# DRAM order of the last layer's q and k, and the wait ahead of its k loads

## What was changed

The channels of q and k of the last layer are ordered by half (even or odd head), dimension and duo instead of dimension and head; the weights, the rotary angles and the head mask follow. The duos of one stack row then lie next to each other in DRAM, and a load is written as two-dimensional, rows by one run. The stores of k and of q count on two semaphores: the first key loads wait for the k stores and the q loads behind them for the q stores. The order of q and k loads changes with it: k of both maps, then q of both maps. The second layer (`a.causal`) keeps its order.

```diff
-            for c in range(NCH) if a.causal else (0,):
-                if chunk in (None, c):
-                    engine.wait_ge(s(f"{a.name}_st{c}"), 16 * len(PAIR_RUNS) * (2 if a.causal else ROPE_UNITS))
+            for c, units in enumerate((2, 2) if a.causal else (2 * NCH, 2)):
+                if which in (None, c):
+                    engine.wait_ge(s(f"{a.name}_st{c}"), 16 * len(PAIR_RUNS) * units)
...
+            def rows_of(dram, half, lo, hi):
+                if a.causal:
+                    return dram.rearrange("j (d n two) t -> two (j d) n t", two=HALVES, d=HD)[half][:, lo:hi, :]
+                return dram.rearrange("j (two d n) t -> two j d n t", two=HALVES, d=HD)[half][:, :, lo:hi, :].rearrange(
+                    "j d n t -> j d (n t)")
...
+            def load_k(m, lo, hi, tokens, name):
+                at = m * (HEADS // HALVES)
+                for half in range(HALVES):
+                    rows = slice(HALF * half, HALF * half + ROWS)
+                    dst = ks[rows, at + lo:at + hi, tokens]
+                    sp.dma_start(dst if a.causal else dst.rearrange("p n t -> p (n t)"),
+                                 rows_of(kd[m][:, :, tokens], half, lo, hi)).then_inc(s(name), 16)
...
-                stores_done(sp, a)
+                stores_done(sp, a, 0)
                 for m in range(a.maps):
-                    load(m, 0, DUOS, 0, slice(0, SEQ), f"a3_ld{m}")
+                    load_k(m, 0, DUOS, slice(0, SEQ), f"a3_ld{m}")
+                stores_done(sp, a, 1)
+                for m in range(a.maps):
+                    load_q(m, 0, DUOS, 0, f"a3_ld{m}")
                 maxima_transfers(sp, a, 0)
...
+    def by_half(m):
+        return m.reshape(-1, HEADS // HALVES, HALVES, HD, C).transpose(0, 2, 3, 1, 4).reshape(-1, C)
...
-        "w3": cat([by_dim(a("L3_attn_W_qkv")[:4 * C]).T, ...
+        "w3": cat([by_half(a("L3_attn_W_qkv")[:4 * C]).T, ...
```

More of the change, by code:

```diff
@@ L418, in loaded, with stores_done @@
             return [("a3_ld0", 64)] if i == 0 else [("a3_ld1", 64)] if i == 1 else [("a3_ld2", 128)]
-        def stores_done(engine, a, chunk=None):
-            for c in range(NCH) if a.causal else (0,):
-                if chunk in (None, c):
-                    engine.wait_ge(s(f"{a.name}_st{c}"), 16 * len(PAIR_RUNS) * (2 if a.causal else ROPE_UNITS))
+        def stores_done(engine, a, which=None):
+            for c, units in enumerate((2, 2) if a.causal else (2 * NCH, 2)):
+                if which in (None, c):
+                    engine.wait_ge(s(f"{a.name}_st{c}"), 16 * len(PAIR_RUNS) * units)
         def attention_transfers(sp, a, qd, kd):
@@ L436, in store @@
                 first = 1 if is_q and not a.causal else 0
+                name = f"{n}_st{unit // 2 if a.causal else int(is_q)}"
+                dst = (qd if is_q else kd)[m, :, :, at:at + width]
                 sp.wait_ge(s("att_parts"), a.after("parts") + unit + 1)
@@ L439, in store, with load_q @@
                     if is_q:
-                        dst, src = qd, ring[:, q_part:q_part + blocks, first:first + width]
+                        src = ring[:, q_part:q_part + blocks, first:first + width]
                     else:
[L442 to L446, removed]
+                        src = ring[:, k_part:k_part + 1, 0:width].to_broadcast([P, blocks, width])
+                    sp.dma_start(dst[j:j + blocks].rearrange("j r t -> r j t"), src).then_inc(s(name), 16)
+            def rows_of(dram, half, lo, hi):
[3 more added lines that the diff above has]
+                    "j d n t -> j d (n t)")
+            def load_q(m, lo, hi, qc, name):
                 at = m * (HEADS // HALVES)
@@ L450, in load @@
                     rows = slice(HALF * half, HALF * half + ROWS)
[L451 to L456, removed]
+                    dst = q_stack(a, qc)[rows, at + lo:at + hi, :]
+                    sp.dma_start(dst if a.causal else dst.rearrange("p n t -> p (n t)"),
+                                 rows_of(qd[m][:, :, qc * a.qwidth:(qc + 1) * a.qwidth], half, lo, hi)).then_inc(s(name), 16)
+            def load_k(m, lo, hi, tokens, name):
[3 more added lines that the diff above has]
+                    dst = ks[rows, at + lo:at + hi, tokens]
+                    sp.dma_start(dst if a.causal else dst.rearrange("p n t -> p (n t)"),
+                                 rows_of(kd[m][:, :, tokens], half, lo, hi)).then_inc(s(name), 16)
+            def load(m, lo, hi, qc, tokens, name):
+                load_q(m, lo, hi, qc, name)
+                load_k(m, lo, hi, tokens, name)
             if a.causal:
@@ L1792 @@
                    a("L2_ffn_W2").transpose(2, 0, 1).reshape(C, -1), down(a("L2_ffn_W3").transpose(0, 2, 1).reshape(-1, C))]),
-        "w3": cat([by_dim(a("L3_attn_W_qkv")[:4 * C]).T, a("L3_attn_W_qkv")[4 * C:].T, down(a("L3_attn_W_proj").T),
+        "w3": cat([by_half(a("L3_attn_W_qkv")[:4 * C]).T, a("L3_attn_W_qkv")[4 * C:].T, down(a("L3_attn_W_proj").T),
                    a("L3_ffn_W_r").T, a("L3_ffn_W_k").T, a("L3_ffn_W_v").T]),
@@ L1803 @@
     inv = (1.0 / np.float32(10000.0) ** (np.arange(0, 2 * HD, 2, dtype=np.float32) / np.float32(2 * HD))).astype(np.float32)
-    angle = np.repeat(np.arange(SEQ, dtype=np.float32)[None, :] * inv[:, None], HEADS, axis=0)
+    angle = np.tile(np.repeat(np.arange(SEQ, dtype=np.float32)[None, :] * inv[:, None], HEADS // HALVES, axis=0), (HALVES, 1))
     cos, sin = np.cos(angle).astype(np.float32), np.sin(angle).astype(np.float32)
@@ L1829 @@
     shared["vpad"] = vpad.reshape(P, 2, -1)
-    shared["headmask"] = np.tile(np.eye(HEADS, 32, dtype=np.float32), (HD, 1))
+    headmask = np.eye(HEADS, 32, dtype=np.float32).reshape(HEADS // HALVES, HALVES, 1, 32)
+    shared["headmask"] = np.ascontiguousarray(headmask.transpose(1, 2, 0, 3).repeat(HD, axis=1)).reshape(P, 32)
     shared["featmask"] = np.tile(np.repeat(np.eye(32, HEADS, dtype=np.float32), 2 * HD, axis=1), (2, 1))
```

## The program it belongs to

```python
q, k = rope(heads(x @ W_q)), rope(heads(x @ W_k))       # 2 maps x 16 heads x 8 dimensions
a = softmax(q @ k.T * hd ** -0.5)                       # per map and head
lam = exp(sum(lq1 * lk1)) - exp(sum(lq2 * lk2)) + LAMBDA_INIT
out = (a[0] - lam * a[1]) @ v
```

## Where the time went without the edit

| | before |
|---|---|
| time, median of 3 runs | 637.6 us (636.56 to 637.7) |
| the profiled execution's own time | 638.56 us |
| its span on the slowest core, core 6 | 636.8 us |
| spans of the other cores | 620.2 to 636.2 us |
| TensorE busy | 477.7 us (75%) |
| VectorE busy | 388.4 us (61%) |
| ScalarE busy | 242.1 us (38%) |
| DMA, share of 16 engines (main queue) | 23.5%, 34.81 MB |
| share of the chain that ended last: TensorE, VectorE, DMA | 49%, 20%, 10% |

### One profiled run, no edit

How to read it: one execution, slowest core, us unless ns; L and a number is a source line. 1 busy time by engine, 2 the same in 40 slices (tenths; PEclk the granted TensorE clock), 3 DMA queues, 4 the chain that set the end, 5 groups by cost and what they waited for, 6 DMA issues and landing times.

```text
span 636.8 us, 8675 instructions; the slowest of 8 cores (620.2 to 636.8 us)
## 1 busy us (share of the span) xinstructions
PE 477.7 (75%) x3380; PEld 226.8 (36%) x3380; DVE 388.4 (61%) x785; ACT 242.1 (38%) x362; POOL 58.1 (9%) x100
## 2 busy tenths in 40 slices
PE   2832757668975399999999699999855363999984
PEld 2421423346433144433344454444322121333332
DVE  4899474653345388777841455545597653999703
ACT  3520332230012025557777322222132212888861
POOL 1022101110010000000000100000041000010100
PEclk9966579656676568889999979999975675999996
DMA  8400001912306750000000727000008275000000
GB/s 228 112 1 0 1 0 24 241 84 50 87 0 162 171 66 3 2 3 2 2 3 3 165 68 211 1 1 0 17 1 247 62 113 74 2 3 2 2 3 8
DMA packets 23791, 35.37 MB, mean 56 GB/s; under 512 B 2734, under 2 KB 16758, under 8 KB 23470
## 3 DMA queue, kind: packets, MB, share of 16 engines
q1 hardware_dynamic: 23750, 34.81, 23.5%
HBM read 27.39 MB, written 7.27 MB: 54 GB/s over the span
## 4 chain that ended last, share of the span: by engine, by line
PE 49%; DVE 20%; DMA 10%; issue 8%; ACT 6%; SPq 4%; POOL 2%; POOLq 0%; ACTq 0%; DVEq 0%
PE ps L681 9%; PE ps L663 5%; PE ps L918 4%; PE ps L927 4%; PE ps L929 4%; PE ps L638 4%; DVE mcol L1256 4%; ACT work L1078 4%; DMA ks<-kd 4%; DMA kd<-work 2%; DVE stats L1317 2%; DVE xn L1328 2%; PE ps L693 2%; PE ps L622 2%; DMA work<-gates 2%
## 5 line engine op out<-in xcount | busy, mean ns | idle before, releaser
L1256 DVE TENSOR_REDUCE mcol<-ps 128x2 f32<-128x1024 f32 (+3 forms) x160 | 164.2, 1062 | 55.2 <-PE ps L622 29.2
L1078 ACT ACTIVATE work<-ps 128x1024 f32<-128x1024 f32 (+3 forms) x160 | 141.5, 897 | 95.9 <-PE ps L663 47.2
L681 PE MATMUL ps<-work 128*32 128x256 f32 (+2 forms) x1216 | 93.2, 381 | 4.6 <-ACT xn L1060 4.3
L638 PE MATMUL ps<-ks,qs 48*128 48x512 bf16 (+4 forms) x320 | 62.9, 399 | 28.0 <-DMA ks<-kd 16.5
L663 PE MATMUL ps<-qs,ks 51*128 51x256 bf16 (+2 forms) x448 | 60.2, 313 | 9.5 <-DMA qs<-mpart 7.5
L1730 POOL TENSOR_TENSOR rstd<-var,mhalf 128x4 f32<-128x4 f32 (+1 forms) x21 | 21.7, 1034 | 271.6 <-DVE var L1323 225.5
L721 PE MATMUL ps<-ident,xn 128*128 128x128 f32 x72 | 19.9, 434 | 30.0 <-DVE xn L1328 29.2
L1596 DVE TENSOR_TENSOR work<-work,ps 128x512 f32<-128x512 f32 x32 | 21.9, 686 | 32.6 <-PE ps L929 29.4
L663 PEld LDWEIGHTS ps<-qs,ks 51*128 51x128 bf16 (+1 forms) x448 | 16.8, 95 | 69.0 <-issue 42.9
L1200 ACT ACTIVATE work<-ps 128x512 f32<-128x512 f32 x32 | 18.9, 597 | 59.1 <-PE ps L927 59.0
L622 PE MATMUL ps<-half 64*128 64x128 bf16 x512 | 39.7, 243 | 0.0
(11 more groups left out here) (256 smaller groups left out, 638.8 us busy)
## 6 DMA issues: line engine op xcount, KB each, us to landing
work<-gates SPq DMA_DIRECT2D x22, 256.0 KB, 9.7
work<-in_vpad SPq DMA_DIRECT2D x2, 2048.0 KB, 17.3
w<-in_w SPq DMA_DIRECT2D x1, 3072.0 KB, 24.8
kd<-work SPq DMA_DIRECT2D x6, 384.0 KB, 3.2
ks<-kd SPq DMA_DIRECT2D x4, 576.0 KB, 13.8
kd<-work SPq DMA_DIRECT2D x6, 256.0 KB, 3.5
work<-in_wmod SPq DMA_DIRECT2D x1, 1152.0 KB
work<-in_rope SPq DMA_DIRECT2D x1, 1024.0 KB, 6.6
```

The costliest lines, as they stand in the source:

```text
L638: last = pe.matmul(ps[:, 2 * a.buffer[use] + half, 0:keys], q_stack(a, qt // a.otiles)[rows, at, qt % a.otiles * P:(qt % a.otiles + 1) * P ...
L681: last = pe.matmul(ps[row:row + STRIP, AV_BANK, lo:hi], v[:, unit // a.maps, kt + j, sl], pslots[:, k % PSLOTS, sl % HALVES, j * a.qwidth ...
L1078: act.activation(pslots[:, k % PSLOTS, :, f:CH], ps[:, buffer:buffer + 2, f:CH], ACT.Exp).then_inc(s(n + "_exp"), 1)
L1256: dve.tensor_reduce(columns[:, i % 2, :, duo, qt % a.otiles, pc], ps[:, buffer:buffer + 2, 0:keys], AX.X, ALU.max).then_inc(s(n + "_mx"), 1)
```

## On the chip

The edit cost 1.7% of the run time.

The changed kernel takes 647.72 us (median of 4 runs, 645.8 to 648.77) against 637.31 us before (median of 4 runs; the 637.6 us above is that of the first three): 10.4 us slower, a ratio of 1.0172 with a 95% interval of 1.0147 to 1.0196. The profiled execution took 647.57 us; the span of its slowest core, core 6 again, is 645.8 us (629.0 to 645.8 us on the eight cores).

What follows compares the result with a forecast made beforehand. TensorE's waits for transfers in the last layer's attention were taken as the bound: 637.6 - 1.8 (front) - 9.1 (large loads) = 626.7, plus a little for loads short of the weights' rate: 627.0 us, range 622.5 to 633.0.

Steps and rivals of the forecast that it cites:

- What bounds the kernel there: Last layer's attention: TensorE idles 9.90 us until the last large key load lands, then is busy to the attention's end.
- If the longer runs reach even 230 GB/s ... all 9.90 us go: Large key loads: 2.88 MB take 12.5 us, landing near 524.5 before TensorE runs dry; 9.1 us gained after VectorE's limit.
- The sum itself, at 180 GB/s "about 7 us go": Large key loads at the lower rate: they take 16 us and about 7 us of TensorE's idle time go.
- The gain of 1.8 us in front: Ahead of the first scores: four key loads issued before the q-store wait, first scores near 497.3 instead of 499.09.
- The strongest way to the other side: Large loads: uneven engine spread or slower long runs, 30 us instead of 20, ending near 645 us; chance 0.05 for slower.

## Review

### Why the prediction was wrong

The change reordered the last layer's q and k in DRAM, so that a large key load's 48 rows became 48 runs of 12 KB instead of 288 of 2 KB, and let the first key loads wait for the k stores alone. The prediction was 627.0 us (622.5 to 633.0), a gain of 10.6 us; measured were 647.72 us, a loss of 10.4 us.

**The main cause of the loss: the new form of the loads used 6 of the 16 DMA engines.** In the DRAM order half, dimension, duo the 48 rows no longer have one stride, so that each load walks DRAM as 6 pairs by 8 dimensions, with 48 rows on the other side. While the large loads ran, the DMA engines were occupied for 36.4% of 16, that is 5.8 of them, and moved 110 GB/s where they had moved 143. TensorE's wait ahead of the third set of scores grew from 9.90 to 18.98 us on the slowest core (the mean of the eight cores' waits there from 8.5 to 16.4 us). From the issue of the first large load to the end of that wait it took 29.7 us instead of 21.8, and 2.3 us more were lost ahead of the first scores; with 0.2 us between, that makes the 10.4. Changing that form alone brought the time back step by step (shares and rates are those of the slowest core while the large loads ran, stretches and waits are means of 8 cores; the last three rows have their ratio to runs of the kernel before made beside them, median 637.3 us):

| form of the loads | share of 16 engines | GB/s | last q store's issue to first scores, us | first large load's issue to resumption, us | wait ahead of the third set, mean (range), us | time, us | ratio to before (95%) |
|---|---|---|---|---|---|---|---|
| before: 48 rows, 2 KB runs, one wait | 104.9% | 143 | 7.7 | 21.8 | 8.5 (7.4 to 9.9) | 637.31 | 1 |
| changed: 6 x 8 rows, 12 KB runs | 36.4% | 110 | 10.0 | 29.7 | 16.4 (13.8 to 19.0) | 647.72 | 1.0172 (1.0147 to 1.0196) |
| 8 x 6 rows, 12 KB runs | 46.7% | 138 | 8.9 | 22.8 | 9.7 (6.0 to 11.8) | 639.57 | 1.0032 (0.9999 to 1.0064) |
| 48 rows of one stride, 12 KB runs | 100.0% | 181 | 7.5 | 19.8 | 6.5 (4.8 to 8.1) | 634.3 | 0.9952 (0.9928 to 0.9977) |
| 48 rows, 2 KB runs, waits as changed | 107.0% | 154 | 7.5 | 21.3 | 7.8 (7.0 to 8.6) | 635.22 | 0.9975 (0.9936 to 1.0015) |

The Trainium skill, page "DMA: Bandwidth & Descriptors", section "Why a DMA increments its semaphore by 16 and not by 1", states the rule: of each side's access pattern the slowest dimension that is not 1 counts, and the largest number up to 16 that divides both is the number of engines used. For 48 and 6 that is 6, for 48 and 8 it is 8, for 48 and 48 it is 16; the shares of 36.4, 46.7 and 100% (5.8, 7.5 and 16 engines) agree.

Point by point:

- *What bounds the kernel there* (TensorE idle for 9.90 us until the last large key load lands, and busy afterwards): right. From the resumption to the end the cores took 101.1 to 101.9 us before and 101.1 to 103.0 us after, so that a longer wait went into the end.
- *"If the longer runs reach even 230 GB/s ... all 9.90 us go"*: this is the step that failed. It took the rate of the layer-2 weights (315 GB/s), which came in 24 KB rows, for a rate of long runs; the changed loads moved 110 GB/s and the wait grew to 18.98 us. The length of the run was only one of three things in which the weights differed. The second was the number of engines, 6 instead of 16. It could have been read from the diff, where the DRAM side says `j d (n t)` with j = 6 where it had said `(j d)`. The third was the number of destination rows, 128 instead of 48: even with all 16 engines busy, the 12 KB runs moved only 181 GB/s. Taking the source from one contiguous tensor did not help (162 GB/s, waits of 4.7 to 9.9 us). Writing 112 rows per transfer in runs of 6 KB did (252 GB/s, waits of 1.0 to 3.1 us, with 17% more bytes in the k loads).
- *The sum itself, at 180 GB/s "about 7 us go"*: over-sized too. With 16 engines and 181 GB/s the mean wait fell from 8.5 to 6.5 us, by 2.0. The sum let the bytes flow from the issue of the first large load, where the core moved 2 GB/s from 511 to 514 us, and compared that with a landing that had this time in it. Two smaller slips do not bear on the outcome: the large loads carry 2.95 MB in the units of the rates, not 2.88, and what VectorE's idle time of 8.74 us leaves of 9.90 is 1.2 us, not 0.8.
- *The gain of 1.8 us in front by issuing key loads before the q stores have landed*: also wrong, in size and in the changed kernel in sign. TensorE's other work ahead of the first scores ends with a VectorE result some 7.0 us after the last q store's issue; four of the eight cores stood at this limit before the change, so that the slowest core could gain about 1.1 us (of 8.11) and those four nothing. With the waits changed alone the mean stretch went from 7.7 to 7.5 us. In the changed kernel it grew to 10.0 us, and all eight cores waited for a q load: on the slowest core SyncE issued the q loads only behind four key loads that took 3.07 us to issue, longer than the 2.27 us that it had waited for the stores, and the q load that the scores waited for then took 5.25 us to land, where 3.2 to 3.6 us had been put down.
- *The strongest way to the other side* (48 long runs spread badly over the 16 engines, large loads of 30 us instead of 20, 645 us): this is what happened. The large loads took 29.7 us instead of 21.8, a little less than priced, and the front lost 2.3 us where the price had a gain of 1.8, so that the nearness of 645 to 647.72 us is in part luck. The chance of 0.05 for it was the error of judgement: the shape of the access pattern in the diff decides it, and it was not worked out.

The Trainium skill, page "SBUF — State Buffer", section "Door 1: The DMA port swizzle (why `[64,N]` ≈ `[32,N]`)", says that partitions 0 to 63 reach only 8 of 16 ports, and gives 196 GB/s for them at 1 MiB and 328 GB/s for all 128. Here 48 rows of one half gave 162 to 181 GB/s and rows 0 to 111 gave 252 GB/s, which agrees in direction and roughly in size; other counts of rows were not tried.

What the longer runs are worth by themselves shows in the last two rows of the table, which differ in the DRAM order and the run length: with 16 engines and 48 rows, 12 KB instead of 2 KB runs moved 181 instead of 154 GB/s and shortened the mean wait by 1.3 us. The medians differ by 0.9 us (635.22 to 634.3), less than the spread of the runs, so that a gain in time from the run length alone is not shown. Why the short runs are slower was not tested and stays open.

### What to carry to other kernels

When a transfer's access pattern is rewritten, first count its outermost dimension on both sides: a row dimension that no longer merges can cost more engines than longer runs give back, and a DMA share well under 100% while a consumer waits for the transfer (36.4% with 6 engines, 46.7% with 8) is the sign of it. If an order for long runs is wanted, choose it so that the rows keep one stride; here dimension, half, duo did that, where half, dimension, duo did not, and turned a loss of 10.4 us into a gain of 3 us (interval 1.5 to 4.6). Before pricing an earlier transfer, look for what else the consumer waits for: cores that already start without a transfer wait show the next limit. Take a reference rate only from a transfer that writes as many rows and uses as many engines.

### What the runs showed of the hardware

- The rate did not fall in proportion to the engines used, as each moved more: 18.3 GB/s each with 6 (110 / 6), 17.2 with 8 (138 / 8), 11.3 with 16 (181 / 16) into 48 rows, and 15.8 with 16 into 112 rows (252 / 16). These are means over windows in which the large loads ran.
- The issue of a transfer became dearer as it used fewer engines: the first four key loads took SyncE 0.77 us each in the 6 x 8 form, 0.70 us in the 8 x 6 form and 0.46 us with 48 rows of one stride (3.07, 2.79 and 1.84 us for four). A third dimension on 16 engines does not do it: 48 rows by 2 runs of 2 KB took 0.47 us each (1.87 us for four).
